# One-core attention and LoRA sandwich: both ends of the attention part rearranged

**Trace summary.** One profiled execution on the slowest core, in us unless ns is written; L12 is line 12 of the kernel. 1 busy time (PEld: TensorE's weight loads), 2 busy tenths in 40 slices (PEclk: granted clock), 3 DMA queues, 4 the chain that ended last, 5 costly groups with the idle time before them and its releaser, 6 DMA issues.

```text
span 2131.7 us, 34075 instructions
## 1 busy us (share of the span) xinstructions
PE 1994.7 (94%) x12192; PEld 971.1 (46%) x12192; DVE 1460.8 (69%) x3459; ACT 842.7 (40%) x1961; POOL 410.6 (19%) x393
## 2 busy tenths in 40 slices
PE   3979999999999999999999976489999999999997
PEld 1434444444444444444444433234444444444443
DVE  6687788787687787787787767665545555555454
ACT  4655555555465555455554535321111111111111
POOL 0132233232222332232222222100000000000000
PEclk8989999999999999999999988789999999999999
DMA  7055475375375464574564535633243242433322
GB/s 291 12 111 102 100 130 102 86 141 108 73 146 100 95 132 92 106 133 82 117 134 90 112 93 140 189 119 111 67 122 99 71 119 60 113 100 79 85 60 60
DMA packets 490773, 228.21 MB, mean 107 GB/s; under 512 B 462722, under 2 KB 462722, under 8 KB 489571
## 3 DMA queue, kind: packets, MB, share of 16 engines
q1 hardware_dynamic: 490594, 225.91, 46.3%
HBM read 76.96 MB, written 33.55 MB: 52 GB/s over the span
## 4 chain that ended last, share of the span: by engine, by line
PE 90%; DVE 5%; issue 2%; POOL 1%; DMA 1%; ACT 1%; SPq 0%; POOLq 0%; DVEq 0%; ACTq 0%
PE ps L595 30%; PE ps L472 11%; PE ps L473 10%; PE ps L474 10%; PE ps L497 6%; PE ps L483 5%; PE ps L484 5%; PE ps L485 5%; PE ps L511 5%; PE ps L617 1%; DVE w_part L647 1%; DVE arena L746 1%; PE ps L628 1%; PE ps L627 1%; DVE region L691 1%
## 5 line engine op out<-in xcount | busy, mean ns | idle before, releaser
L472 PE MATMUL ps<-arena,region 128*128 128x512 f16 x1024 | 392.2, 383 | 0.0
L473 PE MATMUL ps<-arena,region 128*128 128x512 f16 x1024 | 390.7, 382 | 0.0
L474 PE MATMUL ps<-arena,region 128*128 128x512 f16 x1024 | 390.1, 381 | 0.0
L595 PE MATMUL ps<-region 128*128 128x512 f16 x1536 | 342.0, 383 | 12.0 <-DMA region<-attn_scratch 7.4
L842 DVE CUSTOM_DVE_ANT_0 ps<-ps,con,pow 128x384 f32<-128x384 f32 (+3 forms) x512 | 246.9, 555 | 133.6 <-PE ps L497 133.4
L595 PE MATMUL ps<-region,arena 128*128 128x512 f16 x1536 | 337.6, 380 | 0.0
L1162 POOL TENSOR_TENSOR swapped<-swapped,con 128x512 f32<-128x512 f32 x128 | 162.2, 1267 | 909.0 <-DVE swapped L733 901.9
L1090 ACT ACTIVATE ps<-ps,neg_max 128x384 f32<-128x384 f32 (+3 forms) x512 | 258.2, 510 | 89.8 <-DVE neg_max L842 89.8
L1123 ACT ACTIVATE arena<-ps,sm 128x1024 f32<-128x1024 f32 x64 | 77.1, 1205 | 477.8 <-DVE sm L917 477.8
L595 PEld LDWEIGHTS ps<-region 128*128 128x128 f16 x1536 | 151.4, 99 | 197.5 <-issue 15.0
L746 DVE SCALAR_TENSOR_TENSOR arena<-ps,row_inv,arena 128x384 f16<-128x384 f32 (+3 forms) x512 | 239.6, 542 | 1.0 <-ACT arena L1035 1.0
(11 more groups left out here) (121 smaller groups left out, 2259.1 us busy)
## 6 DMA issues: line engine op xcount, KB each, us to landing
arena<-x SPq DMA_DIRECT2D x32, 512.0 KB, 3.7
attn_scratch<-o_st SPq DMA_DIRECT2D x64, 256.0 KB, 2.6
region<-attn_scratch SPq DMA_DIRECT2D x8, 2048.0 KB, 9.0
v_split<-x SPq DMA_DIRECT2D x32, 512.0 KB, 4.2
...
```

What stands on the lines that cost most here:

```text
L472: mm(o, w[:, k, 0, cols], xnt[par][:, k, 0, :], start=(k == 0), stop=False)
L473: mm(o, w[:, k, 0, cols], xnt[par][:, k, 1, :], start=False, stop=False)
L474: last = mm(o, w[:, k, 1, cols], xnt[par][:, k, 0, :], start=False, stop=(k == KT - 1))
L595: last = mm(ps[:, bank + c, :], stationary(k, hl), w[:, k, wl, 512 * c:512 * c + 512], start=(k == 0 and hl == 0 and wl == 0), stop=final)
```

**Old kernel.**

| | us |
|---|---|
| three runs: median (lowest to highest) | 2132.02 (2127.54 to 2132.43) |
| the profiled execution: its time | 2133.54 |
| its span, first to last instruction | 2131.7 |
| busy in the span: PE / DVE / ACT / POOL | 1994.7 / 1460.8 / 842.7 / 410.6 |

**Task.**

```
x = hidden_states                                  # (8, 512, 1024) float32
q, k, v = ln(x) @ Wq, ln(x) @ Wk, ln(x) @ Wv       # 16 heads of 64; q and k are rotated by position
attn = softmax(causal(q k^T) / 8) v                # per batch and head
x = x + ln(attn @ Wo)
y = ln(x) @ weight.T + bias + lora(ln(x))          # rank 16, the adapter is chosen per batch
x = x + ln(y)
```

**Change tried.**

**Start.** The identity and some small columns of the constants are loaded first, ahead of x; the rotation tables and the mask (1536 of the 1702 columns) come after Wv. DVE's layer norm waits for x alone, no longer for the constants. Wv is measured by `squares` on ACT, not by `part_max` on DVE; its scale comes from the root exponent like Q's. Only five V products run ahead of slot 0: four before the Q product, the fifth after the K product. No V product separates Q and K.

**V products a slot later.** `v_slot` is now false in slots 0, 1 and 61, 62, 63. Slot p=0 makes (tile 3, heads 0 to 7), p=1 to 4 the second half of the heads, p=5 to 7 the tiles 0 to 2 of the next batch.

**Last batch.** DVE's `qk_drain(1)` stands directly behind `p_low_part`, ahead of all extra work. W_O and W_F are measured by `squares` on ACT in slots 56 to 59, two quarters per slot, from a load that is made for this alone (the squares overwrite it), so each of the eight quarters is loaded twice. The LoRA tiles are cleared in slot 56 and loaded behind it, measured in 57; W_O's scale is computed in 59, all other scales in 60 (`late_scales`), LoRA is split in 61. W_O's quarters are split one at a time: low parts of 0 in slot 61, 1 and 2 in 62, 3 and W_F's 0 in 63. POOL's `weight_max(W_O)` stands behind both rotations of slot 58 (before: between them), that of W_F ahead of both in slot 60. SP issues `load_o` of batch 0 in slot 62, as soon as the last K product has read its weights, and of batch 1 at the end of slot 62.

**Between the parts.** PE does O of tile 0 first and the last PV (pair 7 of batch 7) behind it. W_F's quarters 1 to 3 are split inside steps 0 and 1, and O of tile 0 and FF of tile 0 wait quarter by quarter (`prepared`). x of the second part lies in the rotation's buffers, so its first two tiles are loaded as soon as the last `qk_low_part` is done. Other buffers move in memory (`u1`, `u2`, `xn2` and the LoRA tiles).

The diff, cut to its core:

```diff
-FIRST_V = (0, 2, 3, 4, 5, 6, 7, 1)
+NV0 = 5
+FIRST_V = (2, 3, 4, 5, 0)
...
         def v_before(kind, p, b):
-            return 2 * ST if kind == 0 and p <= 4 else 8 * B if kind == B - 1 and p > 4 else 8 * b + p + 4
+            return max(NV0, p + 3) if kind == 0 else 8 * B if kind == B - 1 and p > 5 else 8 * b + p + 3
         def v_slot(kind, p):
-            return not (kind == 0 and p < 4) and not (kind == B - 1 and p >= 4)
+            return not (kind == 0 and p + 3 < NV0) and not (kind == B - 1 and p > 4)
+        def v_tile(p):
+            return (3, 0) if p == 0 else (p - 1, 1) if p <= ST else (p - 5, 0)
...
+            sp.dma_start(con[:, 0:C_MASK], consts[:, 0:C_MASK]).then_inc(const_in, 16)
             for t in range(ST):
                 sp.dma_start(x_ring[:, t, :], x_v[0, t]).then_inc(x_in[t], 16)
-            sp.dma_start(con[:, :], consts).then_inc(const_in, 16)
...
+            sp.dma_start(con[:, C_MASK:C_LEN], consts[:, C_MASK:C_LEN]).then_inc(tables_in, 16)
...
+                if last_b and 1 <= p <= 4:
+                    for m in range(2):
+                        w, c = (W_O, m) if p == 4 else late_chunk(p, m)
+                        sp.wait_ge(squares_done, CHUNKS * W_O + 2 * p - 1 + m)
+                        load_raw(w, c, probe=p < 4)
+                if last_b and p == 6:
+                    sp.wait_ge(w_low_done, CHUNKS * W_O + 2)
+                    load_raw(W_O, 3)
+                    sp.wait_ge(qk_done[1], PAIRS * B)
...
+                    load_o(0, 0)
+                if last_b and p == 7:
+                    sp.wait_ge(w_low_done, CHUNKS * W_O + 4)
+                    load_raw(W_F, 1)
...
-            pv_products(PAIRS - 1)
...
+                if kind == 0:
+                    for hl in range(2):
+                        pe.wait_ge(pt_in[hl], 16 * PAIRS * B)
+                    pe.wait_ge(o_low, PAIRS * B - 1)
+                    pv_products(PAIRS - 1)
...
             for n in range(2 * ST):
                 xt_evac(n // 2, n % 2, 0, n, FIRST_XT[n % 3])
-                if n % 2 == 1:
-                    part_max(W_V, n // 2)
...
+                if last_b and p == 5:
+                    lora_split()
+                if last_b and p >= 6:
+                    split_low(W_O, {6: 1, 7: 3}[p])
                 inverse(g)
                 if has_qk:
                     qk_drain(0, g + 1, bank)
                 need(dve, pt_in[1], 16 * g)
                 for n in range(len(UNITS)):
                     p_low_part(g, n)
-                if last_b and p in (1, 2):
-                    part_max(W_O, 2 * (p - 1))
-                    part_max(W_O, 2 * (p - 1) + 1)
+                if has_qk:
+                    qk_drain(1, g + 1, 1 - bank)
...
+                if last_b and p == 4:
+                    late_scales()
+                if last_b and p in (5, 6):
+                    split_low(W_O, {5: 0, 6: 2}[p])
                 if last_b and p == PAIRS - 1:
-                    clear_lora()
-                if has_qk:
-                    qk_drain(1, g + 1, 1 - bank)
+                    split_low(W_F, 0)
...
                 if has_qk:
                     qk_high_part(0, g + 1)
+                if last_b and p < 4:
+                    squares(*late_chunk(p, 0))
...
+                if last_b and p == 4:
+                    weight_max(W_F, 4)
                 if has_qk:
                     rotate(0, g + 1)
+                if has_qk:
+                    rotate(1, g + 1)
                 if last_b and p == 2:
                     weight_max(W_O, 1)
-                if has_qk:
-                    rotate(1, g + 1)
```

368 lines of the change are left out of this document (181 added, 187 removed).

**After the run.** The edit saved 2.2% of the run time.

The changed kernel takes 2084.5 us (median of four runs, 2082.6 to 2085.9) beside 2131.2 us for the kernel before on the same chip: ratio 0.978, 95% interval 0.977 to 0.980. A second series of it gave 2080.6 (2078.0 to 2087.0). 2077 had been forecast, with a range of 2067 to 2097. The profiled execution took 2083.8, its span is 2082.0.

| stretch | before | after | gain | forecast |
|---|---|---|---|---|
| start to first mask of slot 0 | 100.97 | 92.42 | 8.6 | 6.8 |
| slots 0 to 4 | 100.16 | 95.06 | 5.1 | 2.2 |
| slots 5 to 55 | 989.18 | 990.44 | -1.3 | 0 |
| slots 56 to 62 | 165.44 | 146.14 | 19.3 | 25.7 |
| slot 63's first mask to O of tile 2 | 73.93 | 54.95 | 19.0 | 21.4 |

The account below looks back on a forecast made before the run. PE, busy 94% of the span, sets the steady slots' pace; savings lie at the start, last batch and passage. 6.8 + 2.2 + 25.7 + 21.4 = 56.1 us off 2131.7, plus 1.8 around the span, gives 2077 us; range 2067 to 2097.

Parts of the forecast that it names:

- Start: Up to slot 0's first mask: statistics run as x lands, mask at 94.2 instead of 100.97, gain 6.8, bounds 2 and 9.
- the open clock: Start: TensorE's clock during the fifth V product, left open; product ends between 88.0 (full clock) and 90.7, 90 taken.
- Slots 0 and 1 stay: Slots 0 to 4: the first two keep their 38.3 us together; the stretch gains 2.2, bounds 1 and 4.
- recorded bound of 18: Slots 56 to 62: lowest gain, with each of slots 60 to 62 as long as today's 24 us; 25.7 forecast.
- that idle falls before the next slot's first rotation, some 10 us later: Slots 58 and 59: POOL's 7.09 us idle after the reduction, moved behind both rotations; slots 56 to 59 take 19.3 each.
- the scales' term: Slot 60: late_scales, 31 links where 27 took 5.0 us, so 5.7, less some 3 that fit; slot 21.7.
- beside the rotation: Slots 61 and 62: one low part each, half of 4.62 us, placed beside POOL's rotation; slots 20.6 and 20.4.
- rival 1: Passage: bulk loads hold up P's transposes, 10 to 18 us given back, 2087 to 2095; chance 0.2.
- the prediction's own sign of being wrong: Passage: PE waiting for transposes of P in slot 63 or behind O of tile 0; no size given.
- slot 63's near +25: Passage: slot 63's transposes of P land as O of tile 0 ends, at 14.1 / 6 = 2.4 us per MB.
- Steady slots: Loop's 48 slots: 19.26 us each at PE's pace; slower rival from 1.2 us more per slot, chance 0.02.
- slot 58's wait: Slot 58: 7.09 us idle between its rotations goes; slot takes 19.3 instead of 31.0.

Follow-up runs that it names:

- ln_late: Changed kernel with the constants' tables loaded ahead of Wv again and DVE's first statistics waiting for all constants; 2089.2 us, ratio 0.980.
- sin_pad: Changed kernel with 26 unused columns in the table of constants, so mask, cosine and sine begin at multiples of 64 bytes; 2084.1 us.
- best2: On best1: one reduction for W_O, W_F and LoRA in slot 60, scales spread over slots 60 to 62, LoRA's split in slot 63; 2074.4 us.
- best3: On best2: batch 1's load_o behind tile 0's transposes, PV of pair 6 inside O of tile 0, W_F's second quarter split later; 2067.2 us, ratio 0.969.
- warm: Changed kernel with unread filler matmuls in three idle stretches of PE: before K's quarters, at the ends of slots 0 and 1; 2080.2 us.
- best4: On best3: unread filler matmuls in five idle stretches of PE, in slots 0, 1, 61, 62 and ahead of the last PV; 2071.9 us.
- one_reduction: Changed kernel without slot 58's reduction; W_O's maximum is reduced with W_F's and LoRA's in slot 60, its scale computed there; 2085.6 us, ratio 0.978.
- low_behind: Changed kernel with the W_O low parts of slots 61 and 62 moved behind K's low part; 2074.7 us, ratio 0.974.
- o1_late: Changed kernel with batch 1's load of attention output issued behind slot 63's transposes of P; 2082.5 us, ratio 0.976.
- best1: On low_behind: O of tile 0 ahead of PV of pair 6, only W_F's first quarter and x's tiles ahead of slot 63's transposes; 2078.6 us.

**Why the prediction came out as it did.**

The time was 7.5 us above the forecast and inside its range. The gains of the start, of slots 56 to 62 and of the passage lie between their bounds; that of slots 0 to 4 lies above. Slots 56 to 62 and the passage fell short by 8.8 us together, the middle and the part behind by 2.2; the start and slots 0 to 4 gave 4.7 more than forecast. The start's part of that is luck, a clock that stayed up in this execution; the rest is mostly a clock effect that the forecast had not priced.

- **Start.** Right, and for the reason given: ln_late puts the first mask back. Of the two values of the open clock the changed kernel's trace has the full one (5.34 us at 1.00, first mask 92.4), sin_pad the low one (94.7; 94.2 forecast). Of the other eight traces with the same text up to there six have the mask at 91.9 to 92.7, and best2 and best3, where the product begins at the low clock, at 94.0 and 94.1: the 1.8 us above the forecast gain are this execution's clock. The low clock after the 8.2 us of idle fell on K's first quarters, which DVE's low parts spaced anyway. By the rule of the Trainium skill cited in the prediction (TensorE: Matmul & The Clock Gate, HAM oscillation) the spaced quarters could have kept the clock low into the product; sin_pad agrees in part, the changed kernel's trace doesn't.
- **Slots 0 to 4.** "Slots 0 and 1 stay" was the step that failed: 35.7 us instead of 38.3. Slot 1 gave 1.7 of it. Its mean granted clock rose from 0.84 to 0.97 (0.93 to 0.96 in the other traces without fillers), its Q product fell from 6.0 to 5.4, and its scores and the next ones run faster; the fillers of warm and best4 take it to 1.00 and 17.7 us. Slot 0 gave 0.9: its scores begin 3.5 us ahead of the mask, which waits for the adapter table, instead of 2.8. The forecast had priced no clock here.
- **Middle.** Right: the loss of 1.3 is that execution's clock, in slot 40 above all (20.90 at 0.92; 19.26 at 1.00 in the second trace of the same text). In ten of the other traces these 51 slots take 987.2 to 988.9.
- **Slots 56 to 62, the lower bound.** Three slots of 24 beside 77 make 149, a gain of 16.4; the recorded bound of 18 is a slip. The measured 19.3 lies above both.
- **Slot 59.** The failed step is "that idle falls before the next slot's first rotation, some 10 us later". Between the last rotation of a slot and the first of the next POOL is free for 11.62 us (measured ahead of slot 58); the reduction with its idle had to fit there. By the earlier trace rows, 7.09 behind it and nothing ahead, it fitted. Measured are 5.80, 0.41 and 10.31, 16.5 together, so the next rotation came 12.5 us into the slot instead of 7.6. Before the change 6.03 us stood ahead of it as well, but the profile puts them down to the reduction's input, which came 0.5 us ahead of it. Behind the reduction the nine traces that have it in slot 58 between rotations show 9.6 to 10.3, the other reductions of the last batch 6.6 to 8.2; why it is longer in slot 58 is open. one_reduction shows that without it the slot is a steady one. The Trainium skill (GPSIMD Engine Reference, Instruction dispatch) gives approximately 6 us for loading code at the first call of a freshly loaded kernel. The 5.80, 6.94 and 7.94 agree in size, the 10.31 does not; which code is loaded no run here shows.
- **Slot 60.** 23.0 for 21.7: the scales' term was mis-sized. They ran from 1269.3 to 1276.1, 6.8 us instead of 5.7, beside both rotations; best2, which spreads them, takes the slot to 20.2.
- **Slots 61 and 62.** The failed step is the low part "beside the rotation", which the sum took as covered. low_behind shows that it holds up the rotation. The rows tell how: in slot 62 the multiply starts 0.17 us after the low part and ends 0.96 after the low part's end, so it stood still while that ran; in slot 61 the low part, caught behind the end of POOL's multiply, took 0.75 longer, and the add then ended 1.1 after it. The slowed instructions lost 1.9 and 2.0 us. The Trainium skill (SBUF — State Buffer, SBUF: two separate sides) says that DVE with two SBUF inputs and a GpSimd instruction that reads SBUF lock each other out for a whole instruction. The rows agree to some 0.2 us.
- **Passage.** Its first half went as forecast (O of tile 0 at +12.4 for +12.7). Then rival 1's mechanism took 3 us, and the prediction's own sign of being wrong, PE waiting for transposes of P behind O of tile 0, came true. The failed step is "slot 63's near +25", just covered: the first transpose landed there, at +25.5, but the second, whose issue waits for the first's, at +28.9. The price under it was misread as well, though the first landed as forecast: the 14.1 us of the earlier trace rows count from the store's issue at 1383.39, 6.7 us after the first of the loads (1376.72), so the 6 MB took up to 20.8 us, 3.5 per MB and not 2.4. o1_late, best1 and best3 move the hold-up about by order alone. The rule cited from the Trainium skill (DMA: Bandwidth & Descriptors, Queues, rings and completion order) agrees with that; with it, rival 1 was worth more than its chance of 0.2.
- **Steady slots** didn't leave PE's pace, and slot 58's wait went as said.
